# A decoder's first cross-attention: tokens normalised by ScalarE, and GpSimd work moved behind the router

## The chip, the cores and the metric

The kernel is one program on one core of a Trainium2 chip. The metric is the device time of one execution in microseconds. The core has five engines that this text names: TensorE (PE in the profile, its weight loads PEld), VectorE (DVE), ScalarE (ACT), GpSimd (POOL) and the queue that starts transfers (SP). Each works through its own list of instructions in order and waits for the others at semaphores.

## The reference

Two layers of a decoder on 16 sequences of 128 tokens with 128 values each, in 32 bits; each step works on layer-normalised tokens and adds its result to the stream x:

```python
x = x + _L0_attn_ref(_layernorm(x), ...)                 # 16 heads of 64
x = x + _L0_xattn_ref(_layernorm(x), ctx_1024, ctx_1024, mask, ...)   # 16 heads of 8, 120 keys
x = x + _L0_ffn_ref(_layernorm(x), Wr, W1, b1, W2, b2)   # router, 8 experts of 512, 512 tokens each
x = x + _L1_attn_ref(...)                                # 16 heads of 64
x = x + _L1_xattn_ref(ctx_1024, ctx_1024, _layernorm(x), ...)  # one head of 128
x = x + _L1_ffn_ref(...)                                 # router, 16 experts of 64, 4 for each token
def _layernorm(x, axis=-1, eps=1e-05):
    m = jnp.mean(x, axis=axis, keepdims=True)
    v = jnp.var(x, axis=axis, keepdims=True)
    return (x - m) / jnp.sqrt(v + eps)
```

In the first feed-forward step an expert takes the 512 tokens with the largest softmax scores for it; a bias b2 of the expert is added to each of its tokens, times the token's gate.

## The kernel before

The stream x lies in SBUF as the tile `X`: 128 partitions (token position) by 16 sequences of 128 columns. The six steps follow one another; in each, every engine has a function of its own. Most loop over the 16 sequences, two to an iteration, so that each tile has two copies.

**Normalising.** For each step VectorE sums up the statistics (`moments_vector`), GpSimd raises variance to the power -0.5 (`moments_pool`, line 232, tile `rstd`), in two parts: sequences 0 to 11, and 12 to 15. `normalise` (line 234) makes one sequence's tokens, (X - mean) * rstd, in one VectorE instruction at line 239. `mean` is a scalar for each partition; `rstd` is given as a second tensor of 128 columns that repeats one value.

**First cross-attention** (`cross0_*`, lines 730 to 1045). A slot is one sequence b, in four parts u = 0..3 of four heads each. In part u TensorE (`cross0_tensor`) writes scores to the bank `S[u % 2]` (mask at line 775, then three products at lines 80 to 82), transposes the probabilities of two parts ago (line 785), and multiplies them with the values (line 795). Between these lie one transposition of the tokens of b+1 (line 762, u = 0), their query projection (766, u = 1), the transposed inverse sums (803, u = 2) and the output of b-2 (808, 809, u = 0). VectorE (`cross0_vector`) takes the maxima of a part's scores (936), copies transposed probabilities (942), forms inverses (955, u = 1), then the tokens of b+2 (239, u = 1), then the low half of the query (950, u = 2), the division (962) and the output (967, 969). ScalarE (`cross0_scalar`) takes four exponentials for each part (863), the transposed tokens (870), the spread inverses (881), the query in two halves (875, 876), the inverse (888), a piece of W1's high half (923, u = 2) and the values (895, u = 3). TensorE's scores of part n wait until the exponentials of part n-2 are done, since both use one bank. GpSimd (`cross0_pool`) makes the block keys of sequence b+2 in slot b, two products of 1,920 columns (1011), as soon as line 923 of slot b is done, and then a piece of W1's low half (163). The block keys of sequences 0 and 1, a memset and two loads come ahead of its loop.

**Router and experts.** `router_*` goes over the sequences once more: VectorE's tokens (239), a transposition (1222), two copies by ScalarE (1243, 1244), the low half (1263), the product with the router's weights (1230) and the copy of the logits (1273). The tokens of sequence 3 wait for the second part of `rstd`. Then `route0_vector` forms the softmax over the experts (lines 1311 to 1316): row maximum, difference, exponential by ScalarE, sum, reciprocal, product. TensorE has begun the first expert (`up`, lines 80 to 82); between its second and third chunk it transposes the scores (1427), so it waits there for `score_ready`. From there the threshold of each expert is found bit by bit, VectorE and TensorE in turn, between the products of the experts.

**GpSimd beside them.** When x is complete (`stream_ready` at 3) and `rstd` is made, `route0_pool` forms b2 times the head mask (line 1363, 2,048 columns), and `split_attention1_pool` splits the values' weights of the second layer's attention into high and low halves (lines 159 and 163, two pieces). Their results are used behind the first group of experts and in the second layer.

Of the kernel before, what the change touches and what calls it, by code (L numbers as in the profile page):

```python
# [10 lines left out]
ALU = mybir.AluOpType  # L11
ACT = mybir.ActivationFunctionType
AX = mybir.AxisListType

B = 16
T = 128
D = 128
# [19 lines left out]
def need(eng, sem, value):  # L37

    if isinstance(value, int) and value <= 0:
        return  # L40
    eng.wait_ge(sem, value)
# [47 lines left out]
def known_first(b):  # L89
    return isinstance(b, int) and b == 0  # L90


def known_last(b):
    return isinstance(b, int) and b == B - 1
# [85 lines left out]
def loaded(eng, m, name):  # L180
    eng.wait_ge(m.ld[name], LOADED[name])
# [23 lines left out]
def part_columns(part):  # L205
    return (slice(0, EARLY), slice(EARLY, B))[part]
# [28 lines left out]
def normalise(v, m, k, b, dst):  # L235

    if isinstance(b, int) and b in (0, 3):
        v.wait_ge(m.rstd_ready, 2 * k + 1 + b // 3)
    return v.scalar_tensor_tensor(dst, m.X[:, bass.ds(b * D, D)], m.mean[:, bass.ds(b, 1)],  # L239
                                  m.rstd[:, bass.ds(b, 1)].to_broadcast([128, D]), ALU.subtract, ALU.mult)  # L240

# [477 lines left out]
def scale_bias(v, m, name, width):  # L721
# [5 lines left out]

CR_SEMS = ["xn_ready", "xT_in_psum", "xT_ready", "q_proj", "q_high", "q_ready", "kblk_ready", "vblk_ready",  # L730
           "scores_ready", "negmax_ready", "exp_done", "probsT_in_psum", "probsT_ready", "av_done",
           "inv_done", "inv_ready", "invT_in_psum", "invT_ready", "oT_ready", "out_done", "res_done"]

# [116 lines left out]
    return bass.ds(b * (E0 * F0 // B), E0 * F0 // B)  # L850


def cross0_scalar(act, m):
    s, t = m.cr, cr_tiles(m)

    def exps(b, p, u):
        n = U * b + u
        act.wait_ge(s["negmax_ready"], n + 1)
        need(act, s["probsT_in_psum"], n - 3)
        if u == 0:  # L860
            need(act, s["inv_done"], b - 1)
        for j in range(HU):
            ins = act.activation(t.P[u][:, j * KL:(j + 1) * KL], m.S[u % 2][:, j * KL:(j + 1) * KL], ACT.Exp,  # L863
                                 bias=t.negmax[u][:, j:j + 1],
                                 accum_out=t.total[p][:, HU * u + j:HU * u + j + 1])
        ins.then_inc(s["exp_done"], 1)

    def take_xT(b):
        act.wait_ge(s["xT_in_psum"], b + 1)
        act.activation(t.xT, m.PJ[0][:, 0:T], ACT.Copy).then_inc(s["xT_ready"], 1)  # L870

    def take_q(b, p):
        act.wait_ge(s["q_proj"], b + 1)
        bias, scale = m.w["x0bq"][:, 0:1], XHD ** -0.5
        act.activation(t.q[p], m.PJ[0][:, 0:T], ACT.Identity, bias=bias, scale=scale)
        act.activation(t.qT[p][0], m.PJ[0][:, 0:T], ACT.Identity, bias=bias, scale=scale).then_inc(s["q_high"], 1)

    def spread_inverse(b):
        act.wait_ge(s["inv_done"], b + 1)
        need(act, s["invT_in_psum"], b)  # L880
        act.activation(t.spread.rearrange("p (j u d) -> p u j d", j=HU, u=U),
                       t.inverse.rearrange("p (u j) -> p u j", u=U).unsqueeze(3).to_broadcast([128, U, HU, XHD]),
                       ACT.Copy).then_inc(s["inv_ready"], 1)

    def take_inverse(b):
        act.wait_ge(s["invT_in_psum"], b + 1)
        need(act, s["oT_ready"], b)
        act.activation(t.invT, m.MX[:, 0:T], ACT.Copy).then_inc(s["invT_ready"], 1)

    def place_values(b, p):  # L890
        need(act, s["av_done"], U * (b - 1))
        for u in range(U):
            own = t.Vblk[p].rearrange("k (u j c) -> k u j c", u=U, j=HU)[:, u, :, XHD * u:XHD * (u + 1)]
            heads = m.V01[0:KL, bass.ds(b * 2 * D + 32 * u, 32)].rearrange("k (j c) -> k j c", j=HU)
            ins = act.activation(own, heads, ACT.Copy)
        ins.then_inc(s["vblk_ready"], 1)

    loaded(act, m, "x0")
    act.preload_act_table(ACT.Exp)
    take_xT(0)  # L900
    act.wait_ge(m.bias_scaled, 1)
    take_q(0, 0)
    act.wait_ge(m.v01_taken, B // 2)
    act.wait_ge(m.zeroed, 1)
    place_values(0, 0)

    def slots(b, p):
        for u in range(U):
            exps(b, p, u)
            if u == 1 and not known_first(b):  # L910
                spread_inverse(b - 1)
            if u == 0 and not known_last(b):
                take_xT(b + 1)
            if u == 2 and not known_first(b):
                take_inverse(b - 1)
            if u == 1 and not known_last(b):
                take_q(b + 1, 1 - p)
            if u == 3 and not known_last(b):
                place_values(b + 1, 1 - p)
            if u == 2:  # L920
                if known_first(b):
                    loaded(act, m, "ffn0")
                act.activation(m.W1hi[:, w1_piece(b)], m.w["W1"][:, w1_piece(b)], ACT.Copy).then_inc(m.split_hi, 1)  # L923

    for_batches(act, slots)
    spread_inverse(B - 1)
    take_inverse(B - 1)


def cross0_vector(v, m):  # L930
    s, t = m.cr, cr_tiles(m)
# [9 lines left out]
        need(v, s["av_done"], n - 1)  # L941
        v.tensor_copy(t.PT[u % 2][0:KL, :], m.TP[u % 2][0:KL, :]).then_inc(s["probsT_ready"], 1)

    def tokens(b, p):
        need(v, s["xT_in_psum"], b - 1)
        normalise(v, m, 1, b, t.xn[p]).then_inc(s["xn_ready"], 1)

    def low_q(b, p):
        v.wait_ge(s["q_high"], b + 1)
        v.tensor_tensor(t.qT[p][1], t.q[p], t.qT[p][0], ALU.subtract).then_inc(s["q_ready"], 1)  # L950
# [19 lines left out]

    loaded(v, m, "x0")
    scale_bias(v, m, "x0bq", XHD)
    tokens(0, 0)
    tokens(1, 1)
    low_q(0, 0)

    def slots(b, p):
        for u in range(U):
            n = U * b + u
            maxima(b, u)  # L980
            if u == 3 and not known_first(b):
                divide(b - 1, 1 - p)
            if not (known_first(b) and u < 2):
                take_probsT(n - 2, (u - 2) % U)
            if u == 1 and not known_first(b):
                inverses(b - 1, 1 - p)
            if u == 1 and not (isinstance(b, int) and b + 2 >= B):
                tokens(b + 2, p)
            if u == 2 and not known_last(b):
                low_q(b + 1, 1 - p)  # L990
            if u == 1 and known_last(b):
                moments_vector(v, m, 2, 0)
            if u == 0 and not (isinstance(b, int) and b < 2):
                take_output(b - 2)
# [363 lines left out]
def route0_pool(po, m):  # L1358

    t = r0_tiles(m)  # L1360
    po.wait_ge(m.stream_ready, 3)
    loaded(po, m, "ffn0")
    po.tensor_tensor(t.b2sel.rearrange("p (b d) -> p b d", b=B), m.w["b2rep"][:, :].unsqueeze(1).to_broadcast([128, B, D]),
                     m.headmask.unsqueeze(2).to_broadcast([128, B, D]), ALU.mult).then_inc(m.r0["b2_ready"], 1)
# [381 lines left out]
def program(nc, a, out, scratch, layers=6):  # L1746
    with ExitStack() as ctx:
# [17 lines left out]
        def sems(prefix, names):  # L1765
# [50 lines left out]
                             "zeroed"))  # L1816
        m.cr = sems("cr", CR_SEMS)
        m.x1 = sems("x1", X1_SEMS)
# [168 lines left out]
```

## Time and profile before

| | |
|---|---|
| median of three runs | 1095.07 us (1078.03, 1095.07, 1097.09) |
| the profiled execution | 1080.3 us, its span 1078.4 us |
| busy in the span | PE 995.9, PEld 846.4, DVE 645.1, ACT 570.9, POOL 323.2 us |
| mean granted clock of TensorE | 0.96 |
| 0 to 268 us | first attention and set-up, PE 245.2 us busy |
| 268 to 428 us | first cross-attention: PE 141.2, DVE 128.4, ACT 120.9, POOL 111.2 us busy |
| 428 to 451 us | router |
| 451 to 662 us | experts of the first layer |
| 662 to 903, 903 to 943, 943 to 961, 961 to 1078 us | second attention, cross-attention, router, experts |
| line 239 in the 122 us from 283 to 405 us | 13 instructions, mean 2.363 us |
| GpSimd in the router | behind the product of line 1363: cast 0.67 us, difference 1.26 us, twice each, until 440.07 |
| variance (line 224) ends, GpSimd's line 232 starts | 431.48, 431.56 us |

The span runs from the first to the last instruction, so 1.9 us of the time lie around it. Busy time is the sum of instructions' durations; instructions of one engine can overlap at their ends. A clock of 1.00 is TensorE at 2.4 GHz, 0.50 is 1.2 GHz.

### The profile page before, as it was taken

The numbers are of one execution on the slowest core, as the hardware profiler recorded it, in microseconds if no ns is written. First come the engines' busy times: TensorE is split into PE (matmuls) and PEld (weight loads), VectorE is DVE, ScalarE is ACT, GpSimd is POOL, SyncE is SP. The second block draws the span as 40 slices with busy tenths as digits, with TensorE's granted clock in tenths as the row PEclk, the third lists the DMA queues.
The fourth block names the chain that finished last, engine by engine and source line by source line (L and its number), as shares of the span: only waits on it lengthen the run. The fifth ranks groups of instructions, "written<-read, shape, count | busy, mean of one in ns | idle before, by whom it ended". The sixth has DMA issues, their size and how long they took to land.

```text
span 1078.4 us, 28451 instructions
## 1 busy us (share of the span) xinstructions
PE 995.9 (92%) x10050; PEld 846.4 (78%) x10050; DVE 645.1 (60%) x1682; ACT 570.9 (53%) x2310; POOL 323.2 (30%) x231
## 2 busy tenths in 40 slices
PE   4999999998888898799999998899999998977998
PEld 3888888875666665599899998788888886756997
DVE  4777777776788887655611122566666666665433
ACT  2655656542777777444444443566555554543443
POOL 1323323236677784300000000232232236102332
PEclk9999999999899999599999999999999998958999
DMA  5222222233200000000000000000000001000000
GB/s 217 78 81 64 73 78 78 78 121 123 79 1 0 0 0 1 1 1 1 1 2 1 1 1 1 1 2 0 0 0 0 0 1 67 1 0 1 10 10 20
DMA packets 40031, 32.16 MB, mean 30 GB/s; under 512 B 34450, under 2 KB 35748, under 8 KB 39332
## 3 DMA queue, kind: packets, MB, share of 16 engines
q1 hardware_dynamic: 39364, 27.49, 8.1%
q0 software_dynamic: 608, 3.88, 1.0%
q8 instruction: 39, 0.64, 0.3%
q14 instruction: 20, 0.16, 0.0%
HBM read 21.92 MB, written 9.44 MB: 29 GB/s over the span
## 4 chain that ended last, share of the span: by engine, by line
PE 84%; DVE 6%; ACT 4%; issue 3%; POOL 1%; DMA 0%; DVEq 0%; ACTq 0%; SPq 0%; POOLq 0%
PE PJ L1399 11%; PE S L392 6%; PE PJ L372 6%; PE TP L404 6%; PE PJ L378 6%; PE MX L435 5%; PE S L80 3%; PE S L82 3%; PE S L81 3%; PE OV L1634 3%; PE OV L426 3%; PE OV L423 3%; PE PJ L80 2%; PE TP L80 2%; PE TP L81 2%
## 5 line engine op out<-in xcount | busy, mean ns | idle before, releaser
L500 ACT ACTIVATE arena<-S,small 128x128 f32<-128x128 f32 x512 | 180.9, 379 | 83.1 <-DVE small L586 83.1
L695 POOL TENSOR_TENSOR arena<-arena,small 128x512 f32<-128x512 f32 x128 | 133.1, 1040 | 304.6 <-DVE small L592 304.6
L1399 PEld LDWEIGHTS PJ<-W,arena 128*128 128x128 f32 x1024 | 122.7, 192 | 5.0 <-ACT arena L1466 0.3
L1399 PE MATMUL PJ<-W,arena 128*128 128x128 f32 x1024 | 123.2, 275 | 0.0
L586 DVE TENSOR_REDUCE small<-S 128x4 f32<-128x512 f32 x128 | 82.5, 686 | 56.8 <-PE S L392 56.8
L500 ACT ACTIVATION_READ_ACCUMULATOR arena<-S,small 128x1 f32 x512 | 111.9, 219 | 0.0
L232 POOL TENSOR_TENSOR rstd<-st,consts 128x12 f32<-128x12 f32 (+1 forms) x12 | 19.8, 1651 | 300.4 <-DVE st L224 300.4
L863 ACT ACTIVATE arena<-S,small 128x120 f32<-128x120 f32 x256 | 89.6, 377 | 35.0 <-DVE small L936 25.1
L1497 DVE SCALAR_TENSOR_TENSOR X<-PJ,arena,X 128x128 f32 (+1 forms) x96 | 27.0, 344 | 111.1 <-PE PJ L1399 111.1
L1466 ACT ACTIVATE arena<-S,b1T 128x512 f32<-128x512 f32 x64 | 43.8, 689 | 92.6 <-PE S L82 92.3
L522 ACT ACTIVATE arena<-PJ 128x512 f32<-128x512 f32 x64 | 38.3, 598 | 92.9 <-PE PJ L82 92.8
L598 DVE COPY arena<-TP 128x512 f32<-128x512 f32 x128 | 86.9, 679 | 0.2 <-PE TP L404 0.2
L392 PEld LDWEIGHTS S<-arena 64*128 64x128 f32 x1024 | 62.2, 187 | 23.6 <-issue 23.6
L392 PE MATMUL S<-arena 64*128 64x128 f32 x1024 | 74.4, 285 | 0.3 <-DVE arena L581 0.2
L372 PE MATMUL PJ<-XTs,wqkv 128*64 128x64 f32 x2048 | 72.1, 228 | 1.9 <-ACT arena L512 1.2
L372 PEld LDWEIGHTS PJ<-XTs,wqkv 128*64 128x64 f32 x2048 | 65.7, 142 | 8.6 <-issue 3.4
L404 PE MATMUL TP<-consts,arena 128*128 128x128 f32 x512 | 70.1, 280 | 0.2 <-POOL arena L695 0.2
L378 PE MATMUL PJ<-XTs,wqkv 128*128 128x128 f32 x512 | 68.3, 283 | 2.2 <-ACT arena L512 1.6
L239 DVE SCALAR_TENSOR_TENSOR xn<-X,mean,rstd 128x128 f32 (+1 forms) x80 | 65.2, 820 | 3.6 <-POOL rstd L232 3.6
L378 PEld LDWEIGHTS PJ<-XTs,wqkv 128*128 128x128 f32 x512 | 62.4, 196 | 5.8 <-ACT arena L512 4.8
L1011 POOL TENSOR_TENSOR Kblk_parts<-KT0hi,consts 128x1920 fp32r<-128x1920 f32 x16 | 54.3, 3396 | 38.2 <-ACT W1hi L923 35.8
L435 PE MATMUL MX<-w_o,arena 128*128 128x128 f32 x512 | 62.5, 275 | 0.8 <-DVE arena L607 0.8
(278 smaller groups left out, 2249.7 us busy)
## 6 DMA issues: line engine op xcount, KB each, us to landing
v_scratch<-arena SPq DMA_DIRECT2D x16, 512.0 KB, 2.6
arena<-v_scratch SPq DMA_DIRECT2D x16, 512.0 KB, 4.2
W<-in_W SPq DMA_DIRECT2D x2, 2048.0 KB, 10.4
wqkv<-in_wqkv POOLq DMA_DIRECT2D x1, 1536.0 KB, 6.8
W<-in_w13T POOLq DMA_DIRECT2D x1, 1152.0 KB, 5.9
X<-in_x SPq DMA_DIRECT2D x1, 1024.0 KB, 4.9
out<-X SPq DMA_DIRECT2D x4, 256.0 KB, 2.2
ctxT<-in_ctxT SPq DMA_DIRECT2D x1, 960.0 KB, 10.1
```

Of the source, the lines that this page charges most:

```text
L80: pe.matmul(out, lhsT[1], rhs[0], start=start, stop=False)
L372: ins = pe.matmul(bank[half * 64:half * 64 + 64, c * 64:c * 64 + 64], w[:, (2 * c + g) * 64:(2 * c + g) * 64 + 64], t.xT[p][:, half * 64:h ...
L378: ins = pe.matmul(bank[:, c * T:(c + 1) * T], w[:, chunk * 128:(chunk + 1) * 128], t.xT[p], start=True, stop=True)
L392: ins = pe.matmul(m.S[half][:, j * 128:(j + 1) * 128], t.Q[p][rows, pair], t.K[p][rows, pair], start=True, stop=True)
L404: ins = pe.transpose(m.TP[half][:, j * 128:(j + 1) * 128], t.P[u][:, j * 128:(j + 1) * 128], m.ident)
L435: ins = pe.matmul(m.MX[:, 0:D], t.OT[p][:, c * T:(c + 1) * T], m.w["w_o"][:, c * D:(c + 1) * D], start=(c == 0), stop=(c == 7))
L500: ins = act.activation(t.P[u][:, j * 128:(j + 1) * 128], m.S[u % 2][:, j * 128:(j + 1) * 128], ACT.Exp, bias=t.negmax[u][:, j:j + 1], accu ...
L586: v.tensor_reduce(t.negmax[u], m.S[u % 2][:, :].rearrange("p (j k) -> p j k", j=HU), AX.X, ALU.max, negate=True).then_inc(s["negmax_ready" ...
L598: v.tensor_copy(t.PT[u], m.TP[u % 2][:, :]).then_inc(s["probsT_ready"], 1)
L695: po.tensor_tensor(P, P, t.inverse[u].unsqueeze(2).to_broadcast([128, HU, 128]), ALU.mult)\
L863: ins = act.activation(t.P[u][:, j * KL:(j + 1) * KL], m.S[u % 2][:, j * KL:(j + 1) * KL], ACT.Exp, bias=t.negmax[u][:, j:j + 1], accum_ou ...
L1399: ins = pe.matmul(m.PJ[e % 2][:, i * D:(i + 1) * D], H[:, c * GT + i * T:c * GT + (i + 1) * T], m.w["W2"][:, (e * C0 + c) * D:(e * C0 + c ...
```

## The change

In `normalise` the instruction becomes a `tensor_scalar` with two scalars for each partition, mean and rstd, for all the steps that use it. In the first cross-attention alone the tokens go to ScalarE: one activation Identity with scale rstd and bias -mean * rstd, in part u = 1 of the slot behind the query's two copies. VectorE forms the bias in `st1` once for each of the two parts of the sequences (`cross0_shift_vector`). In `route0_pool` the wait is on the router's 16 copied logits in place of the complete stream; the splits stand behind it in GpSimd's list, so they begin later as well.

```diff
@@ normalise
-    return v.scalar_tensor_tensor(dst, m.X[:, bass.ds(b * D, D)], m.mean[:, bass.ds(b, 1)],
-                                  m.rstd[:, bass.ds(b, 1)].to_broadcast([128, D]), ALU.subtract, ALU.mult)
+    return v.tensor_scalar(dst, m.X[:, bass.ds(b * D, D)], m.mean[:, bass.ds(b, 1)], m.rstd[:, bass.ds(b, 1)],
+                           ALU.subtract, ALU.mult)
@@ new functions
+def cross0_shift_vector(v, m, part):
+    cols = part_columns(part)
+    v.wait_ge(m.rstd_ready, 3 + part)
+    v.scalar_tensor_tensor(m.st1[:, cols], m.mean[:, cols], -1.0, m.rstd[:, cols], ALU.mult, ALU.mult)\
+        .then_inc(m.cr["shift_ready"], 1)
+def cross0_tokens_scalar(act, m, b, p):
+    s, t = m.cr, cr_tiles(m)
+    if isinstance(b, int) and b in (0, 3):
+        act.wait_ge(s["shift_ready"], 1 + b // 3)
+    need(act, s["xT_in_psum"], b - 1)
+    act.activation(t.xn[p], m.X[:, bass.ds(b * D, D)], ACT.Identity, bias=m.st1[:, bass.ds(b, 1)],
+                   scale=m.rstd[:, bass.ds(b, 1)]).then_inc(s["xn_ready"], 1)
@@ cross0_scalar
     act.preload_act_table(ACT.Exp)
+    cross0_tokens_scalar(act, m, 0, 0)
+    cross0_tokens_scalar(act, m, 1, 1)
     take_xT(0)
...
                 take_q(b + 1, 1 - p)
+            if u == 1 and not (isinstance(b, int) and b + 2 >= B):
+                cross0_tokens_scalar(act, m, b + 2, p)
@@ cross0_vector
     scale_bias(v, m, "x0bq", XHD)
-    tokens(0, 0)
-    tokens(1, 1)
+    cross0_shift_vector(v, m, 0)
     low_q(0, 0)
...
-            if u == 1 and not (isinstance(b, int) and b + 2 >= B):
-                tokens(b + 2, p)
+            if u == 1 and known_first(b):
+                cross0_shift_vector(v, m, 1)
@@ route0_pool
-    po.wait_ge(m.stream_ready, 3)
+    po.wait_ge(m.rt["logits_ready"], B)
```

## Rows read from the trace of the kernel before

**Rows 1.** Timeline of one slot of the cross-attention: start, duration, engine, line.

```profile
341.83 3.40 POOL L1011 TENSOR_TENSOR Kblk_parts<-KT0lo,consts 128x1920 fp32r<-128x1920 f32 x1
343.32 0.38 PE L82 MATMUL S<-Kblk_parts,q_parts 128*128 128x480 f32 x1
343.01 2.36 DVE L239 SCALAR_TENSOR_TENSOR xn<-X,mean,rstd 128x128 f32 x1
345.30 0.64 DVE L936 TENSOR_REDUCE small<-S 128x4 f32<-128x480 f32 x1
346.06 0.36 ACT L863 ACTIVATE arena<-S,small 128x120 f32<-128x120 f32 x1 [1.41 <-PE TP L785]
347.67 0.37 PE L775 MATMUL S<-maskb,identb 128*128 x1 [0.65 <-ACT arena L863]
348.26 3.40 POOL L1011 TENSOR_TENSOR Kblk_parts<-KT0hi,consts 128x1920 fp32r<-128x1920 f32 x1 [2.29 <-ACT W1hi L923]
```

**Rows 2.** Timeline of the slot of sequence 14, which has no token work.

```profile
406.25 0.36 PE L775 MATMUL S<-maskb,identb 128*128 128x480 bf16 x1 [0.66 <-ACT arena L863]
412.54 0.39 ACT L876 ACTIVATE q_parts<-PJ,x0bq 128x128 fp32r<-128x128 f32 x1
412.79 0.39 ACT L863 ACTIVATE arena<-S,small 128x120 f32<-128x120 f32 x1
414.69 0.38 PE L775 MATMUL S<-maskb,identb 128*128 128x480 bf16 x1
```

**Rows 3.** Timeline, the query projection in the slots of sequences 1 and 14.

```profile
283.45 0.49 PE L766 MATMUL PJ<-XTs,x0Wq 128*128 128x128 f32 x2
410.73 0.49 PE L766 MATMUL PJ<-XTs,x0Wq 128*128 128x128 f32 x2
```

**Rows 4.** Timeline of the router, where GpSimd's product and splits meet the tokens.

```profile
432.55 3.60 POOL L1363 TENSOR_TENSOR arena<-b2rep,consts 128x2048 f32<-128x2048 f32 x1
432.69 3.60 DVE L239 SCALAR_TENSOR_TENSOR xn<-X,mean,rstd 128x128 f32<-128x128 f32 x1 [1.01 <-POOL rstd L232]
438.87 1.35 DVE L239 SCALAR_TENSOR_TENSOR xn<-X,mean,rstd 128x128 f32 x1
450.46 0.17 DVE L1273 COPY arena<-PJ 128x8 f32<-128x8 f32 x1 [0.29 <-PE PJ L1230]
```

**Rows 5.** Timeline, a VectorE sum of two SBUF inputs beside a GpSimd product.

```profile
231.89 1.04 POOL L695 TENSOR_TENSOR arena<-arena,small 128x512 f32<-128x512 f32 x1 [1.48 <-DVE small L592]
232.30 0.66 DVE L216 TENSOR_TENSOR mean<-stats 128x12 f32<-128x12 f32 x1
```

**Rows 6.** Timeline of the first steps behind the last logits.

```profile
450.98 0.29 DVE L1312 TENSOR_TENSOR arena<-arena,small 128x128 f32<-128x128 f32 x1
452.26 0.29 DVE L1316 TENSOR_TENSOR arena<-arena,small 128x128 f32<-128x128 f32 x1
453.42 0.42 PE L1427 MATMUL MX<-consts,arena 128*128 128x128 f32 x1
```

**Rows 7.** Stretches: length, busy PE, PEld, DVE, ACT, POOL (instructions), clock, DMA, GB/s.

```profile
428.00:456.00 28.00, 19.17 (x63) 14.74 (x62) 18.44 (x69) 10.67 (x37) 8.34 (x6) 0.51 0.00 1
456.00:516.00 60.00, 60.00 (x418) 54.93 (x418) 30.96 (x188) 24.11 (x36) 0.00 (x0) 1.00 0.00 1
```

**Rows 8.** Activations by form: line, shapes, count, busy us, mean ns.

```profile
L875 ACT ACTIVATE arena<-PJ,x0bq 128x128 f32<-128x128 f32 x16 | 6.0, 376 | 0.9 <-PE PJ L766 0.9
```

**Rows 9.** Timeline of the start of the cross-attention.

```profile
264.11 3.40 POOL L1011 TENSOR_TENSOR Kblk_parts<-KT0lo,consts 128x1920 fp32r<-128x1920 f32 x1
265.86 2.06 DVE L239 SCALAR_TENSOR_TENSOR xn<-X,mean,rstd 128x128 f32<-128x128 f32 x2
```

**Rows 10.** VectorE groups by form: a product with one pointer scalar, and the token form.

```profile
L1344 DVE TENSOR_SCALAR arena<-arena,small 128x128 f32<-128x128 f32 x1 | 0.3, 286 | 0.0
L239 DVE SCALAR_TENSOR_TENSOR arena<-X,mean,rstd 128x128 f32 x6 | 2.1, 348 | 0.0
```

**Rows 11.** The function table load of the cross-attention.

```profile
L899 ACT ACT_TABLE_LOAD x1 | 1.3, 1283 | 0.0
```

More of the change, by code:

```diff
@@ L723, in scale_bias @@
     v.tensor_scalar(m.w[name][:, 0:1], m.w[name][:, 0:1], width ** -0.5, None, ALU.mult).then_inc(m.bias_scaled, 1)
-CR_SEMS = ["xn_ready", "xT_in_psum", "xT_ready", "q_proj", "q_high", "q_ready", "kblk_ready", "vblk_ready",
+CR_SEMS = ["shift_ready", "xn_ready", "xT_in_psum", "xT_ready", "q_proj", "q_high", "q_ready", "kblk_ready", "vblk_ready",
            "scores_ready", "negmax_ready", "exp_done", "probsT_in_psum", "probsT_ready", "av_done",
@@ L942, in take_probsT @@
         v.tensor_copy(t.PT[u % 2][0:KL, :], m.TP[u % 2][0:KL, :]).then_inc(s["probsT_ready"], 1)
-    def tokens(b, p):
-        need(v, s["xT_in_psum"], b - 1)
-        normalise(v, m, 1, b, t.xn[p]).then_inc(s["xn_ready"], 1)
     def low_q(b, p):
```

## The prediction

> **What bounds the kernel now.** I began with busy time by stage. In both attention stages and the experts TensorE is busy nearly throughout, and the tokens, 0.35 us of VectorE a sequence, stand in VectorE's spare time, so the new form of line 239 earns nothing there. The edit can act in the first cross-attention, the routers and what follows the first router.
>
> Next I read the timeline of one slot [rows 1]. The scores of part 2 are complete at 343.32 + 0.38 = 343.70. Their maxima (936) begin only at 345.30, because the tokens in front of them on VectorE last from 343.01 to 345.37. That instruction has 0.35 us of work [rows 10]; it waited for GpSimd's product of 341.83 to 345.23 and ended 0.14 us behind it. The exponentials follow at 346.06, and the next slot's scores, which need their bank, at 347.67, 1.61 us later. The chain of waits has TensorE without a gap in the rest of the slot.
>
> The slot of sequence 14 has no tokens [rows 2]: a natural experiment. It takes 414.69 - 406.25 = 8.44 us, TensorE without a gap. From the projection in slot 1 to that in slot 14 [rows 3] are 410.73 - 283.45 = 127.28 us, 13 slots of 9.79 us.
>
> In the router [rows 4] the tokens of sequence 3 take 3.60 us beside GpSimd's b2 product of equal length, and those at 438.87 take 1.35 us beside a split. The last logits are copied at 450.46 + 0.17 = 450.63.
>
> **Part 1, tokens on ScalarE.** VectorE loses 2.36 us a slot, so the maxima can start at once. ScalarE gains one activation of 128 columns in front of part 2's exponentials. It has no row: pointer scale and SBUF source are new. The nearest is line 875 [rows 8], same size and pointer bias, 0.376 us. What counts is how far it pushes the next instruction. In [rows 2] line 876 lasts 0.39 but the exponentials start 0.25 behind its start. So the push is between 0.25 (that overlap) and 0.39 us (none, as long as line 876); I take 0.30.
>
> In the frame of slot 14, exponentials start 412.79 - 406.25 = 6.54 us into the slot. With the token 6.84, and scores of the next slot 1.61 later [rows 1], 8.45. TensorE's own work allows 8.44. The slot comes to 8.45, between 8.44 and 8.54; I take 8.47 for small slips. Gain 127.28 - 13 * 8.47 = **17.2 us**, between 16.3 and 17.6.
>
> The Trainium skill, in "VectorE: DVE Perf Modes", section "The TRN2 errata", speaks against the move: ScalarE pays 224 cycles before the columns for an SBUF source, 172 for PSUM. The difference at its 1.2 GHz is an estimated 0.04 us a token, which would make the push 0.34 and the slot 8.49, so the gain 16.9. No row here has this activation from SBUF.
>
> The new waits: a token waits for the transposition of the sequence before it, long done. GpSimd's cycle does not bind: it idles 2.29 us ahead of its block at 348.26 [rows 1] in a slot of 9.79, so 7.5 of work stand against 8.47. The keys made from 348.26 on are ready 6.75 later and used nearly two slots later. Line 950, VectorE's other instruction with two SBUF inputs, ends in the gap today; with the gap at 1 us it may wait up to 0.4 us for the block, which delays no maxima, since the scores of part 3 are complete only later. Without that cover it costs 0.4 a slot, 5 us in all.
>
> **Part 2, the bias vector and the start.** Today two tokens on VectorE wait for GpSimd's product until 267.51 [rows 9]. The vector has two SBUF inputs and waits there too; then come 0.17 us for it and the first activation, 0.38, against a token of 0.35 that ran at once. Cost **0.4 us**, between 0.2 and 0.6. The memset, loads and low query behind are shifted no further. The second vector waits for `rstd` part 2, finished 2 us before it is reached; 0.
>
> **Part 3, router.** GpSimd's product and both splits leave the router. The two long tokens lose 3.60 - 0.35 = 3.25 and 1.35 - 0.35 = 1.0 us; overlap at the restart gives some back, I take **4.0 us** gained, between 3.3 and 4.3.
>
> **Part 4, where the product goes.** It starts when the last logits are there, and there VectorE has its softmax: the difference (1312) starts 0.35 behind the copy's end, the product (1316) at 1.63, the scores' transposition on TensorE at 2.79 [rows 6]. Does an instruction as theirs wait for GpSimd? [Rows 5]: a sum of 12 columns with two SBUF inputs lasts 0.66 us and ends 0.03 behind GpSimd's product of 231.89 to 232.93. Yes. GpSimd follows VectorE's variance by 0.08 us in the router, so it is ahead of line 1312. So with t from the copy's end: b2 product 0.1 to 3.7; difference done 3.8; exponential, sum and reciprocal until 4.8; GpSimd's cast of 0.67 to 4.4 and first difference of 1.26 to 5.7, which blocks line 1316 until 5.8; transposition at 5.85 in place of 2.79. Cost **3.1 us**, between 0 and 3.3. The second split ends at 7.6 and delays the first bit's instructions by 0.5, hidden under two more chunks of `up`. From then on no GpSimd work is left. Queued behind the moved wait are only the splits and the next `rstd`, due over 190 us later; the bias product is due behind the eighth expert, over 60 us later. Neither costs anything. The moved step issues no transfer.
>
> The clock was 0.51 from 428 to 456 us and 1.00 behind it [rows 7]: it rose 5.3 us after TensorE had begun to work without a gap. The pause now falls in that stretch. If it does not matter, 0; if the 2.7 us before the pause do not count towards the rise, TensorE runs 2.7 more at half speed and loses 1.4. I take **0.7**.
>
> **Part 5, shorter tokens elsewhere.** A pointer `tensor_scalar` on 128 SBUF columns took 286 ns, the present form 348 [rows 10]: 0.06 us, or 0 if two pointers cost more. A router's chain passes one token for every two sequences, 8 in the second and 6 behind sequence 3 in the first, 14 * 0.06: **0.8 us** in both and the cross-attention of layer 2, between 0 and 1.5.
>
> The Trainium skill, "SBUF — State Buffer", section "Who interferes with whom", says this form may run in a two-port mode that excludes even a GpSimd instruction that only writes. No row shows a collision of that sort; by the page a token beside a short GpSimd write loses tenths of a us, within the slips above.
>
> **Sum.** -17.2 + 0.4 - 4.0 + 3.1 + 0.7 - 0.8 = -17.8 us. The durations are those of the profiled execution, 1080.3 us (span 1078.4 and 1.9 around it), so 1062.5, say 1063. That execution is 14.8 below the median shown and near the lowest run, 1078.03. From the median, the same sum gives 1095.1 - 17.8 = 1077.3; the sum does not explain the 17 us between the runs.
>
> **The rivals.**
> Forecast, 1063 (own range 1060 to 1067): chance 0.55.
> *GpSimd's product hides.* VectorE's difference gets in first, or TensorE's stall is covered; then the 3.8 of part 4 fall away: 1059. For it: the race at 0.1 against 0.35 us is narrow. Against: line 1316 would still meet it. Chance 0.12.
> *Another wait takes the place in the slot.* Line 950 behind GpSimd, or a ScalarE that is now busy 7.9 of 8.5 us and late for the bank, holds the slot at 9.1 us. Then 13 * 0.6 = 8 us are lost: 1071. For it: all four engines come within 1 us of the slot's length at once. Against: slot 14 ran at 8.44 with everything but 0.3 us of ScalarE. Chance 0.20.
> *The gain isn't there.* If the maxima were not what holds the slot, only the small terms remain: about 1080. [Rows 2] speak against it. Chance 0.06.
> *Slower.* ScalarE's tokens come between exponentials, and if Identity with two pointers needed another function table, two loads of 1.28 us [rows 11] a slot would stand ahead of part 2's exponentials: 6.54 + 0.30 + 2.57 + 1.61 = 11.02, 1.23 over today, 13 times: 1080.3 + 16 + 0.4 - 1.0 = 1096. The point from which it decides is a push of 9.79 - 1.61 - 6.54 = 1.64 us. Against: lines 875 and 876 are Identity between exponentials, and the stage shows one load. Chance 0.03; 0.04 is left for what I don't see.
>
> **Numbers.** The cases reach from 1059 to 1080; the bounds of part 4 and 5 add 2 below. With the runs' own spread (1077 for the same gain from the median) the range is 1057 to 1081. About 2% (22 us) is what a measurement of this kernel can tell from no change. Like against like, 17.8 us is 1.6% and within it, and only the first rival reaches 2%; against the median shown, 1063 would be 2.9% below, and I give a quarter to the forecast being measured that way. Faster 0.38, same 0.58, slower 0.04.
>
> **What would show it.** Line 936 of part 2 starting within 0.1 us of the scores' end; a slot of 8.4 to 8.5 us and the projections of slots 1 and 14 about 110 apart; no VectorE instruction over 0.7 us in the stage; one table load; the router some 18 us long; line 1312 at about 3.5 us and TensorE idle for 3 us ahead of 1427; the clock's rise later than 5.3 us behind the first expert product. I am wrong if the slots stay above 9 us, or if line 1312 keeps its 0.29 us.

## The result, and the profile after

The changed kernel has a median of 1063.84 us over five runs, the kernel before 1095.07 over five; like against like the ratio is **0.9855 [0.9841, 0.9869]**. Three of the five executions before and two of the five now (the profiled one of the changed kernel, 1081.71 us, among them) are about 17 us longer, as the second layer's cross-attention takes 57 us at a clock of 0.51 there and 39 in the profile of the kernel before, so the medians can't be set against each other, and the ratios and the times of the experiments leave such executions out.

The change is worth 1.45%, some 15.6 us, within the 2% that count as no change, where the sum said 17.8. The number forecast, 1063, is met, but not the gain: against the median shown, 1095.07, it would have been 32 us. The same source run again (e1) gave 1061.71 us and 0.9848 [0.9835, 0.9861]. The stages that are read below all lie ahead of the second layer's cross-attention.

**A slot.** The timeline of the changed kernel in the slot that [rows 1] show of the kernel before (start, duration, engine, line, and in brackets the engine's idle time ahead and its releaser):

```profile
337.09 0.37 PE L775 MATMUL S<-maskb,identb 128*128 x1
...
342.53 0.38 PE L82 MATMUL S<-Kblk_parts,q_parts 128*128 128x480 f32 x1
...
342.94 0.66 DVE L956 TENSOR_REDUCE small<-S 128x4 f32<-128x480 f32 x1 [0.64 <-PE S L82]
...
343.46 0.38 ACT L892 ACTIVATE q_parts<-PJ,x0bq 128x128 fp32r<-128x128 f32 x1
...
343.71 0.52 ACT L865 ACTIVATE xn<-X,st,rstd 128x128 f32 x1
...
344.09 0.38 ACT L879 ACTIVATE arena<-S,small 128x120 f32<-128x120 f32 x1
...
345.73 0.37 PE L775 MATMUL S<-maskb,identb 128*128 x1
...
346.33 3.40 POOL L1026 TENSOR_TENSOR Kblk_parts<-KT0hi,consts 128x1920 fp32r<-128x1920 f32 x1 [1.16 <-ACT W1hi L943]
```

The scores of part 2 are complete at 342.91 and their maxima (now line 956) begin at 342.94, not 1.6 us later. The 2.36 us that held them are gone. In ScalarE's list the token (865) begins 0.25 us behind line 892, and the exponentials (879) 0.38 behind the token. They begin 7.00 us into the slot that starts at 337.09, and the next slot at 345.73, 8.64 later. GpSimd still idles 1.16 us ahead of its block at 346.33. From the projection in slot 1 to that of slot 14 [rows 3] it is now

```profile
281.03 0.49 PE L766 MATMUL PJ<-XTs,x0Wq 128*128 128x128 f32 x2
...
393.47 0.49 PE L766 MATMUL PJ<-XTs,x0Wq 128*128 128x128 f32 x2
```

112.44 us, or 8.65 a slot: 14.8 us less than 127.28, not 17.2.

**The start.** The bias vector waits for GpSimd's product as its tokens did [rows 9], then ScalarE makes two tokens:

```profile
262.92 3.40 POOL L1026 TENSOR_TENSOR Kblk_parts<-KT0lo,consts 128x1920 fp32r<-128x1920 f32 x1
...
264.67 1.67 DVE L856 SCALAR_TENSOR_TENSOR st<-mean,rstd 128x12 f32<-128x12 f32 x1
...
266.38 0.88 ACT L865 ACTIVATE xn<-X,st,rstd 128x128 f32<-128x128 f32 x2 [12.46 <-DVE st L856]
...
267.68 0.49 PE L766 MATMUL PJ<-XTs,x0Wq 128*128 128x128 f32 x2 [0.37 <-ACT XTs L886]
```

From the last sum of the stream (line 613, at 264.08) to the first projection it is 3.60 us, where it was 3.20: the 0.4 of the forecast. In e1 it is 3.75.

**Behind the last logits** the timeline of the changed kernel has in place of [rows 6]

```profile
428.97 0.17 DVE L1288 COPY arena<-PJ 128x8 f32<-128x8 f32 x1 [0.29 <-PE PJ L1245]
...
429.22 3.61 POOL L1378 TENSOR_TENSOR arena<-b2rep,consts 128x2048 f32<-128x2048 f32 x1 [14.07 <-DVE arena L1288]
...
429.50 3.48 DVE L1327 TENSOR_TENSOR arena<-arena,small 128x128 f32<-128x128 f32 x1
...
433.96 0.97 DVE L1331 TENSOR_TENSOR arena<-arena,small 128x128 f32<-128x128 f32 x1
...
434.99 0.48 PE L1442 MATMUL MX<-consts,arena 128*128 128x128 f32 x1 [2.85 <-DVE arena L1331]
...
436.06 0.72 DVE L1339 TENSOR_TENSOR small<-small 128x1 uint32<-128x1 uint32 x1 [0.20 <-DVE arena L1335]
```

The copy of the logits ends at 429.14. GpSimd's product follows at once, line 1327 (1312 before) lasts 3.48 us in place of 0.29, line 1331 (1316) meets GpSimd's first difference, and the transposition comes at 434.99, 5.85 us behind the copy, against 2.79. TensorE stands still for 2.85 us. The clock in two stretches [rows 7]:

```profile
428.00:440.00 12.00, 8.58 (x24) 6.47 (x24) 8.27 (x21) 4.75 (x9) 7.38 (x5) 0.50 0.00 0
440.00:456.00 16.00, 16.00 (x114) 14.73 (x114) 7.66 (x48) 7.14 (x11) 0.00 (x0) 1.00 0.01 2
```

Before, it rose 5.3 us behind the first expert product. Now that product is at 429.24 and the rise at about 440, 11 us later, 2.85 of them TensorE's pause.

**The token form** elsewhere, by shape (columns: count, busy us, mean ns, idle):

```profile
L239 DVE TENSOR_SCALAR arena<-X,mean,rstd 128x128 f32 x6 | 2.1, 347 | 0.2
```

347 ns, where the old form took 348 [rows 10].

### The profile page after: what moved, and what is told of

Same layout as the page of the kernel before. It is cut to its first block, busy times and chain, and to the rows that moved or that the text cites. A ratio compares the mean times of both kernels' runs of the same rounds, so it can differ in the third digit from the quotient of the medians.

```text
span 1079.9 us, 28453 instructions
## 1 busy us (share of the span) xinstructions
PE 1010.0 (94%) x10050; PEld 860.6 (80%) x10050; DVE 620.0 (57%) x1668; ACT 576.5 (53%) x2326; POOL 323.1 (30%) x231
## 4 chain that ended last, share of the span: by engine, by line
PE 87%; DVE 5%; ACT 3%; issue 2%; POOL 1%; DMA 0%; ACTq 0%; DVEq 0%; SPq 0%; POOLq 0%
PE PJ L1414 11%; PE S L392 6%; PE PJ L372 6%; PE TP L404 6%; PE PJ L378 6%; PE MX L435 5%; PE S L80 3%; PE S L82 3%; PE S L81 3%; PE OV L1649 3%; PE OV L426 3%; PE OV L423 3%; PE PJ L80 2%; PE TP L80 2%; PE TP L785 2%
## 5 line engine op out<-in xcount | busy, mean ns | idle before, releaser
L500 ACT ACTIVATION_READ_ACCUMULATOR arena<-S,small 128x1 f32 x512 | 111.9, 218 | 0.0
L879 ACT ACTIVATE arena<-S,small 128x120 f32<-128x120 f32 x256 | 90.7, 397 | 15.1 <-DVE small L956 14.9
L581 DVE COPY arena<-PJ 128x512 f32<-128x512 f32 x64 | 55.1, 861 | 13.4 <-PE PJ L378 6.8
L879 ACT ACTIVATION_READ_ACCUMULATOR arena<-S,small 128x1 f32 x256 | 62.4, 244 | 0.0
```

What stands on the lines that cost most here:

```text
L500: ins = act.activation(t.P[u][:, j * 128:(j + 1) * 128], m.S[u % 2][:, j * 128:(j + 1) * 128], ACT.Exp, bias=t.negmax[u][:, j:j + 1], accu ...
```

## The experiments

Each ratio is against executions of the kernel before that were run beside the experiment; where the median and the ratio give different distances from e1, both are given. To read the experiments, one execution of each is cut into stages at four marks on TensorE: projections of slots 1 and 14 (line 766), the last logits' product, and the first transposition of the second layer's attention. Times in us, from the timeline of each:

| kernel | slots 1 to 14 | a slot | slot 14 to last logits | last logits to second attention |
|---|---|---|---|---|
| before | 127.28 | 9.79 | 39.09 | 223.01 |
| changed | 112.44 | 8.65 | 34.87 | 227.15 |
| e1, changed, again | 112.55 | 8.66 | 34.89 | 228.14 |
| e2, old wait | 112.54 | 8.66 | 38.80 | 222.30 |
| e3, moved wait alone | 127.83 | 9.83 | 35.05 | 226.51 |
| e4, token form alone | 126.90 | 9.76 | 38.97 | 223.14 |
| e5, VectorE's token in part 2 | 110.07 | 8.47 | 39.10 | 223.15 |
| e6, ScalarE's token in part 0 | 110.08 | 8.47 | 35.00 | 226.43 |
| e7, two tokens | 117.48 | 9.04 | 35.04 | 226.26 |
| e8, product in pieces | 112.55 | 8.66 | 35.86 | 221.86 |
| e9, e6 and e8 | 110.07 | 8.47 | 35.04 | 223.19 |
| e10, product behind the scores | 112.46 | 8.65 | 34.88 | 224.34 |

**e1: the changed kernel again.**

> The changed kernel once more, to have its trace at full clock in the second cross-attention and a second ratio. Theory: 15 to 16 us below the kernel before (ratio 0.985 to 0.986), a slot of the first cross-attention 8.65 us, the router 4.0 us shorter and the way from the last logits to the second bit 4.1 us longer. Rival: the slot of 8.65 and the late clock belong to that one trace; then the slot comes out at 8.45 and the ratio at 0.983.

Measured: 1061.71 us (1060.61 to 1064.82), 0.9848 [0.9835, 0.9861]. The gain is the same. Its stages sum up to the difference from the kernel before: 1.0 earlier at the last sum of the stream, 0.6 later from there to the first projection, 1.3 earlier in the ramp from that projection to the one of slot 1, slots -14.7, router -4.2, experts +5.1, the rest 0.0, together -15.5, which is the difference of the two spans (1078.45 and 1062.97).

The 1.0 and the 1.3 belong to no edit; they go with TensorE's granted clock. The ramp takes 15.0 or 15.1 us in the kernel before, e5 and e7, where the clock stays at 0.50 until about 279 us, and 13.4 to 13.8 in all the others, where it is at 1.00 by 275; e3 and e4, with the old slots, are among the others. One stretch of the ramp, before and in e1 (columns as in [rows 7]):

```profile
276.00:278.00 2.00, 2.00 (x9) 1.64 (x7) 0.80 (x2) 0.99 (x6) 0.00 (x0) 0.50 0.96 406
276.00:278.00 2.00, 1.58 (x16) 0.99 (x14) 2.00 (x5) 2.00 (x11) 0.00 (x0) 1.00 0.96 399
```

In the same way the last sum of the stream lies at 265.1 to 265.4 where the clock drops to 0.50 for some 3 us from about 237 or 238 on, as in the kernel before, and at 264.1 to 264.4 where it doesn't, as in the changed kernel, e1, e4, e8 and e9. Why it comes out one way or the other is not shown. So a time of this kernel has some 2 us in it that no edit made.

**e2: the wait of GpSimd put back.**

```diff
@@ route0_pool, in the changed kernel
-    po.wait_ge(m.rt["logits_ready"], B)
+    po.wait_ge(m.stream_ready, 3)
```

> The changed kernel with GpSimd's b2 product and splits back at their old place, behind the complete stream. Theory: the moved wait gains 4.0 us in the router and loses 3.1 us to the softmax behind GpSimd and 1.0 us to the late clock, so nothing: within 0.5 us of the changed kernel. Rival: the moved wait is a gain of its own of 3 to 4 us; then this kernel is 3 to 4 us slower than the changed one.

Measured: 1063.16 us, 0.9861 [0.9847, 0.9875], 1.4 us slower than e1, and as near to the 1063.84 above. The intervals overlap, so no difference is shown, and the rival's 3 to 4 us are out. The router takes its 3.9 us back, the stage behind it gives up 5.8. Moving the product shifts the same collision from the one place to the other.

**e3: that wait alone, in the kernel before.**

```diff
@@ route0_pool, in the kernel before
-    po.wait_ge(m.stream_ready, 3)
+    po.wait_ge(m.rt["logits_ready"], B)
```

> The kernel before with the moved wait alone. Theory: as before within 0.5 us (ratio 1.000), line 1312 at 3.5 us in place of 0.29. Rival: 3 to 4 us faster (ratio 0.997).

Measured: 1076.7 us, 0.9991 [0.9979, 1.0003]: the interval holds 1, so no change is shown, nor the rival's 3 to 4 us. The stages: router -4.0, experts +3.5. Line 1312 lasts 3.48 us in place of 0.29.

**e4: the token form alone, tokens still on VectorE.**

```diff
@@ normalise, in the kernel before
-    return v.scalar_tensor_tensor(dst, m.X[:, bass.ds(b * D, D)], m.mean[:, bass.ds(b, 1)],
-                                  m.rstd[:, bass.ds(b, 1)].to_broadcast([128, D]), ALU.subtract, ALU.mult)
+    return v.tensor_scalar(dst, m.X[:, bass.ds(b * D, D)], m.mean[:, bass.ds(b, 1)], m.rstd[:, bass.ds(b, 1)],
+                           ALU.subtract, ALU.mult)
```

> The kernel before with the tensor_scalar form of the tokens alone, in every stage; the first cross-attention keeps its tokens on VectorE. Theory: in the trace the new form takes 0.34 us, as the old, and it waits for GpSimd just as long; the ratio is 1.000 within 0.001 and line 239 keeps its 2.36 us in the first cross-attention. Rival, that the second input tensor is what makes it wait: the tokens take 0.34 us there, and the kernel is 13 to 17 us faster.

Measured: 1077.7 us, 0.9994 [0.9985, 1.0004]. VectorE's instructions of the slots by form (count, busy us, mean ns):

```profile
L239 DVE TENSOR_SCALAR xn<-X,mean,rstd 128x128 f32 x10 | 23.0, 2298 | 0.0
```

The form with one SBUF tensor and two scalars waits for GpSimd just as the form with two tensors did, 2.3 us, and saves nothing where it runs alone.

**e5: the tokens stay on VectorE, one part later.**

```diff
@@ cross0_vector, slots, in the kernel before
-            if u == 1 and not (isinstance(b, int) and b + 2 >= B):
-                tokens(b + 2, p)
             if u == 2 and not known_last(b):
                 low_q(b + 1, 1 - p)
+            if u == 2 and not (isinstance(b, int) and b + 2 >= B):
+                tokens(b + 2, p)
```

> The kernel before, with VectorE's tokens moved from part 1 to part 2 of the slot, behind the low query, where GpSimd is idle in the trace of before; nothing goes to ScalarE. Theory (what held the slot was the maxima behind a token instruction that waited for GpSimd): the slot falls from 9.79 to 8.5 to 8.7 us, and the kernel is 14 to 17 us faster, as much as by ScalarE. Rival (ScalarE's help is what counts, or the token now waits for GpSimd in part 2, since GpSimd's gap shrinks with the slot): the slot stays above 9.2 us, gain under 8 us.

Measured: 1063.29 us, 0.9855 [0.9833, 0.9876], the whole gain of the change without ScalarE. The timeline of e5:

```profile
338.27 0.38 PE L775 MATMUL S<-maskb,identb 128*128 x1
...
342.03 3.40 POOL L1011 TENSOR_TENSOR Kblk_parts<-KT0lo,consts 128x1920 fp32r<-128x1920 f32 x1
...
344.13 0.66 DVE L936 TENSOR_REDUCE small<-S 128x4 f32<-128x480 f32 x1 [0.64 <-PE S L82]
...
344.90 0.39 ACT L863 ACTIVATE arena<-S,small 128x120 f32<-128x120 f32 x1
...
345.30 0.28 DVE L950 TENSOR_TENSOR q_parts<-arena,q_parts 128x128 fp32r<-128x128 f32 x1
345.39 0.79 POOL L163 TENSOR_TENSOR W1lo<-W,W1hi  x1
...
345.50 0.82 DVE L239 SCALAR_TENSOR_TENSOR xn<-X,mean,rstd 128x128 f32 x1
...
346.25 0.65 DVE L936 TENSOR_REDUCE small<-S 128x4 f32<-128x480 f32 x1
...
346.73 0.38 PE L775 MATMUL S<-maskb,identb 128*128 x1
```

GpSimd's long product is over at 345.43. The maxima of part 2 (344.13) start as soon as their scores are there. The token (239) meets only the short split at 345.39 and lasts 0.82 us. Part 3's maxima behind it start at 346.25, 0.24 us after their scores are complete (346.01), and cost nothing: ScalarE comes to part 3's exponentials only at 346.92, behind its line 923. The slot runs from 338.27 to 346.73. What cost the slot was not VectorE's work, nor that the token is VectorE's, but that it stood ahead of part 2's maxima while GpSimd's product still had over 2 us to run.

**e6: ScalarE's token in part 0.**

```diff
@@ cross0_scalar, slots, in the changed kernel
             if u == 0 and not known_last(b):
                 take_xT(b + 1)
+            if u == 0 and not (isinstance(b, int) and b + 2 >= B):
+                cross0_tokens_scalar(act, m, b + 2, p)
...
-            if u == 1 and not (isinstance(b, int) and b + 2 >= B):
-                cross0_tokens_scalar(act, m, b + 2, p)
```

> The changed kernel with ScalarE's token in part 0 of the slot, behind the transposed tokens, where ScalarE idles 0.86 us for the maxima of part 1. Theory (the slot of 8.65 us is ScalarE's way to the exponentials of part 2, which the token pushes by 0.38): the slot falls to 8.44 to 8.52 us, the kernel is 1.7 to 2.7 us faster than the changed one. Rival (the slot is held by TensorE and the loop's own cost): no change within 0.5 us.

Measured: 1059.07 us, 0.9821 [0.9804, 0.9838], 2.6 below e1 (2.9 by the ratios). ScalarE's timeline in e6, with the start of the slot on TensorE at 337.31:

```profile
337.31 0.38 PE L775 MATMUL S<-maskb,identb 128*128 x1
...
340.57 0.29 ACT L886 ACTIVATE XTs<-PJ 128x128 f32<-128x128 f32 x1
340.72 0.51 ACT L865 ACTIVATE xn<-X,st,rstd 128x128 f32 x1
341.88 0.36 ACT L879 ACTIVATE arena<-S,small 128x120 f32<-128x120 f32 x1 [0.64 <-DVE small L956]
...
343.69 0.39 ACT L892 ACTIVATE q_parts<-PJ,x0bq 128x128 fp32r<-128x128 f32 x1
343.94 0.39 ACT L879 ACTIVATE arena<-S,small 128x120 f32<-128x120 f32 x1
```

The token lies where ScalarE waits for maxima anyway: it still idles 0.64 us behind it. Part 2's exponentials follow line 892 by 0.25 us, at 6.63 in the slot, and the slot is 8.47.

**e7: the token made twice.**

```diff
@@ cross0_scalar, slots, in the changed kernel
                 cross0_tokens_scalar(act, m, b + 2, p)
+                act.activation(m.arena[:, 14848:14976], m.X[:, bass.ds((b + 2) * D, D)], ACT.Identity,
+                               bias=m.st1[:, bass.ds(b + 2, 1)], scale=m.rstd[:, bass.ds(b + 2, 1)])
```

> The changed kernel with ScalarE's token activation done twice in each of the 14 slots, the second into columns that nobody reads. Theory: each slot is longer by the push of one more activation, 0.36 to 0.40 us, 8.65 to 9.03, and the kernel 4.5 to 5.3 us slower than the changed one. Rival (TensorE holds the slot and ScalarE has room): under 1 us slower.

Measured: 1067.4 us (1067.26 to 1069.23), 0.9899 [0.9881, 0.9918], 5.6 above e1 (5.5 by the ratios), a little more than was expected. Its ScalarE timeline:

```profile
340.41 0.52 ACT L865 ACTIVATE xn<-X,st,rstd 128x128 f32 x1
340.79 0.51 ACT L938 ACTIVATE arena<-X,st,rstd 128x128 f32 x1
341.18 0.38 ACT L879 ACTIVATE arena<-S,small 128x120 f32<-128x120 f32 x1
```

Each of the two pushes what follows by 0.38 or 0.39 us, and the slot grows from 8.66 to 9.04, by 0.38. So the slot follows part 2's exponentials one to one, and the push is measured by itself. The 13 slots make 4.9 of the 5.6 us between the two medians. The rest is within what the ramp alone varies: it takes 15.1 us in the profile of e7, 1.4 more than in that of e1.

**e8: GpSimd's product in 16 pieces between the experts' counts.**

```diff
@@ route0_pool, in the changed kernel
-    po.wait_ge(m.rt["logits_ready"], B)
...
-    po.tensor_tensor(t.b2sel.rearrange("p (b d) -> p b d", b=B), m.w["b2rep"][:, :].unsqueeze(1).to_broadcast([128, B, D]),
-                     m.headmask.unsqueeze(2).to_broadcast([128, B, D]), ALU.mult).then_inc(m.r0["b2_ready"], 1)
+    for b in range(B):
+        po.wait_ge(m.r0["counted"], b + 1)
+        po.tensor_tensor(t.b2sel[:, b * D:(b + 1) * D], m.w["b2rep"][:, :],
+                         m.headmask[:, b:b + 1].to_broadcast([128, D]), ALU.mult).then_inc(m.r0["b2_ready"], 1)
+    po.wait_ge(m.e0["add_done"], E0 + 2)
@@ in TensorE's list, the product with b2sel
-    pe.wait_ge(r["b2_ready"], 1)
+    pe.wait_ge(r["b2_ready"], B)
```

> The changed kernel with the b2 product in 16 pieces of 128 columns, each behind the count of one bit, and the splits behind the first group of experts. Theory: nothing of GpSimd meets the softmax, so the router's 4.0 us are kept: the scores' transposition 2.8 us behind the last logits, the clock's rise 5.3 us behind them, and the kernel 3.5 to 4.5 us faster than the changed one. Rival (the bits' chain is now held up, piece after piece): gain under 1.5 us, with VectorE's two-input steps of the bits at 0.4 us and more.

Measured: 1058.03 us, 0.981 [0.9793, 0.9826], 3.7 below e1 (4.1 by the ratios), as expected. The two profiles differ by more, 6.8 us in their spans, 6.3 of them behind the logits. The profiled execution of e1, 1064.82 us, is the longest of its five, 3.1 over their median, and part of the 6.3 is the clock: e9, with the same GpSimd work, has 223.19 in that stage, 1.3 more than e8. In both the clock rises at about 433.3, but in e8 that is 3.0 us behind the copy of the last logits, in e9 6.1. The router of e8 is 1.0 us longer than that of e1; its clock fell to 0.50 already 15.7 us behind the projection of slot 14, in e1 18.9 us. The timeline of e8 behind its last logits (copied by 430.32):

```profile
430.67 0.29 DVE L1327 TENSOR_TENSOR arena<-arena,small 128x128 f32<-128x128 f32 x1
...
431.95 0.29 DVE L1331 TENSOR_TENSOR arena<-arena,small 128x128 f32<-128x128 f32 x1
...
433.11 0.35 PE L1444 MATMUL MX<-consts,arena 128*128 128x128 f32 x1
...
434.76 0.40 POOL L1379 TENSOR_TENSOR arena<-b2rep,consts 128x128 f32<-128x128 f32 x1 [18.42 <-DVE arena L1340]
```

Lines 1327 and 1331 have their 0.29 us again and the transposition (here line 1444) comes 2.79 us behind the copy, as in [rows 6]. The pieces follow the counts, and lines 1339 and 1345 keep their 0.16 us, so the rival is out. The splits, behind the tenth `add_done`, cost nothing that shows.

**e9: e6 and e8 together.**

> The token of ScalarE in part 0 of the slot and the b2 product in pieces behind the counts of the bits, both together on the changed kernel. Theory (two separate places, the slots and the way from the last logits to the bits): the gains add, 2.6 + 3.9 = 6.5 us below the changed kernel, ratio to the kernel before 0.978 to 0.980. Rival (one eats the other, through the clock's rise or later work that was hidden): under 5 us, ratio above 0.980.

Measured: 1055.51 us (1054.8 to 1057.17), 0.9786 [0.9773, 0.98]. It is the fastest of all, 6.2 us below e1 (6.7 by the ratios), where e6 and e8 alone give 2.6 and 3.7: the gains add. It is 2.1% below the kernel before, with an interval that reaches just to 2%.

**e10: the whole product, but behind the scores.**

```diff
@@ route0_pool, in the changed kernel
-    po.wait_ge(m.rt["logits_ready"], B)
+    po.wait_ge(m.r0["score_ready"], 1)
```

> The changed kernel with the b2 product, whole, and the splits begun when the softmax is done in place of when the logits are there. Theory: the softmax is free again, so the scores' transposition lies 2.8 us behind the last logits; the first bit's two-input step waits for the product, which ends 5.7 us behind the logits, so the first bit's sum on TensorE comes about 1 us late; 2.5 to 3.5 us faster than the changed kernel. Rival (the bits' chain is as tight as the softmax): gain under 1 us.

Measured: 1059.1 us (1057.81 to 1064.05), 0.983 [0.9808, 0.9852], 2.6 below e1, 1.9 by the ratios, so at the lower edge of what was expected or just under it. The timeline of e10:

```profile
432.37 0.29 DVE L1331 TENSOR_TENSOR arena<-arena,small 128x128 f32<-128x128 f32 x1
...
432.74 3.61 POOL L1378 TENSOR_TENSOR arena<-b2rep,consts 128x2048 f32<-128x2048 f32 x1 [15.99 <-DVE arena L1331]
...
434.55 1.82 DVE L1339 TENSOR_TENSOR small<-small 128x1 uint32<-128x1 uint32 x1 [0.20 <-DVE arena L1335]
...
437.48 0.80 DVE L1345 TENSOR_TENSOR small<-small 128x1 f32<-128x1 f32 x1
...
438.32 0.52 DVE L1339 TENSOR_TENSOR small<-small 128x1 uint32<-128x1 uint32 x1
```

The product passes the softmax and meets the chain of bits behind it: the first line 1339 lasts 1.82 us, and the splits catch 1345 and the next 1339. These three last 2.66 us more than their 0.16 each, where the softmax in the changed kernel lost 3.06 until the transposition. Behind the logits it has 3.8 us less than e1 and 2.8 less than the changed kernel's own profile, of which the clock is a part (below). It is a smaller collision, not none.

## Why the prediction was right or wrong

**The reading of the bound was right**, with one slip: TensorE idles twice in the slot of [rows 1], 0.65 us for the bank at 347.67 and 0.55 us for VectorE's copy (942) at 346.60. Both stand behind the same wait on VectorE. That maxima behind a waiting token hold the slot is shown from two sides: with the token elsewhere on VectorE (e5) or on ScalarE (changed, e6) the wait goes, and with the new form alone (e4) it stays, with a slot of 9.76 us. The rival *the gain isn't there* is out.

**The step that failed is the size of part 1.** "I take 0.30" for the push and 8.47 for the slot; it is 8.65, also over its upper bound of 8.54, and the gain is 14.8 us in place of 17.2, under its lower bound of 16.3. Three things add up: a push of 0.38, a frame of 6.63 and not 6.54, and next scores 1.64 later, not 1.61.

*The push.* It is 0.38, measured by itself in e7. The overlap that the prediction preferred was right: line 892 lasts 0.38 and its successor starts 0.25 behind it, the token lasts 0.52 and its successor starts 0.38 behind it, so each overlaps what follows by 0.13 or 0.14. What was wrong is the token's duration, taken from line 875. The trace of the kernel before had the rows to do better, ScalarE by form:

```profile
L1243 ACT ACTIVATE XThi<-MX 128x128 f32 x12 | 3.3, 277 | 8.0 <-PE MX L1222 8.0
L875 ACT ACTIVATE arena<-PJ,x0bq 128x128 f32<-128x128 f32 x16 | 6.0, 376 | 0.9 <-PE PJ L766 0.9
L1355 ACT ACTIVATE arena<-arena 128x128 f32<-128x128 f32 x1 | 0.3, 309 | 1.5 <-DVE arena L1312 1.5
```

From PSUM without a pointer 277 ns, from PSUM with a pointer bias 376, from SBUF without a pointer 309 (an exponential). With one pointer more and the source in SBUF the estimate is 376 + 99 + 32 = 507 ns; the changed kernel has a mean of 515. No experiment took the two apart. The Trainium skill's rule ("VectorE: DVE Perf Modes", "The TRN2 errata", an SBUF source costs ScalarE more) pointed to 0.34 for the push and a gain of 16.9. The rows agree with the rule, 0.03 us where its estimate was 0.04. The larger part, 0.10, goes with the second pointer and stood in no term.

*The frame.* Slot 14 had its exponentials of part 2 at 6.54 us, but a looped slot has them at 6.63 where ScalarE makes no token (e5: 344.90 - 338.27) or makes it in its idle time (e6). That the 0.09 come from slot 14 standing outside the loop is read from the traces alone (its exponentials of part 1 are at 4.48, those of a looped slot at 4.57); no run tried it.

With 6.63 + 0.38 + 1.64 the slot is 8.65; with two tokens 9.03 (measured 9.04); with none 8.27, less than TensorE's own work, which then decides, at 8.47 in e5 and e6: there TensorE does not idle at all in the 13 slots, where it idles 0.12 us a slot in the changed kernel and 1.19 before. The natural experiment told truly what the wait costs, and not to a tenth of a microsecond where the next bound lies, and 13 slots multiply tenths.

**Part 2** was right: 0.4 in the changed kernel's profile, 0.6 in e1, both within its bounds. The second vector cost nothing that shows.

**Part 3** was right: -4.0 forecast; measured are -4.2 (changed and e1) and -4.0 (e3) from slot 14 to the last logits.

**Part 4.** The mechanism and the 3.1 us were right (the transposition 5.85 behind the copy, 3.06 later than before), so *GpSimd's product hides* is out. The clock's 0.7 was too small in its middle. The whole term, 3.8, is to be compared with the stage behind the logits: +4.1 in the changed kernel, +5.1 in e1, +3.5 in e3, +3.4 in e6 and +3.3 in e7. With 3.06 for the transposition that leaves 0.2 to 2.1, over the bound of 1.4 once. That this rest is the clock's is argued, not isolated by a run. What the rise does differs from run to run. In the changed kernel's profile it is late, at about 440. In e1 it came during the pause, earlier than the 5.3 us named as a sign, and was lost again, and so it was in e6 (e1 in stretches of 2 us, columns as in [rows 7]):

```profile
434.00:436.00 2.00, 0.15 (x2) 0.15 (x2) 1.58 (x5) 1.97 (x3) 1.92 (x3) 1.00 0.00 0
438.00:440.00 2.00, 1.91 (x6) 1.62 (x7) 1.06 (x9) 0.59 (x1) 0.00 (x0) 0.50 0.00 0
444.00:446.00 2.00, 2.00 (x17) 1.87 (x16) 0.95 (x6) 0.65 (x2) 0.00 (x0) 1.00 0.00 0
```

The clock was 1.00 while TensorE had 0.15 us of work, 0.50 when it worked again, and 1.00 from 444 on.

**Part 5 failed**: -0.8 forecast, 0 measured. The row taken, 286 ns for a pointer `tensor_scalar`, has the same source, SBUF, but one pointer and one operation; with two of each it is 347. The end of the range that was named, "0 if two pointers cost more", holds, though whether the pointer or the operation costs the 61 ns is not shown. Nor does the form save the wait for GpSimd (e4). The prediction had from the Trainium skill ("SBUF — State Buffer", "Who interferes with whom") that this form may run in a two-port mode; by the same section an instruction with one SBUF input outside such a mode would not wait. The 2.3 us of e4 agree with such a mode, but 347 ns show no gain in rate, and the two pointers lie in SBUF as well, so why it waits stays open.

*Another wait takes the place in the slot* had a chance of 0.20 at 9.1. Something of it is true: line 966 (950 before) does wait for GpSimd, and ScalarE is what holds the slot, not TensorE. But that costs 0.18 us a slot over the forecast, not 0.63, and e6 takes it away.

*Slower* is out: no table load stands in the slots of the changed kernel or of e1.

**The sum.** In e1 the steps named make -14.7 + 0.6 - 4.2 + 5.1 = -13.2 of the -15.5 us between the spans, where the forecast was -17.8. The rest is the 1.0 ahead of the stage and the 1.3 of the ramp, which go with the clock. That the time came out at 1063 is luck for the same reason: the sum was 2.2 too large against the 15.6 measured, and it was taken from an execution of 1080.3 us, 2.0 over the 1078.28 that 23 executions of the kernel before have as their median. The 2.9% that the prediction gave for 1063 against 1095, with a chance of a quarter to be measured that way, was no reading of the profile; like against like it said 1.6%, and 1.45% is measured. No measurable change had the highest chance, 0.58, and that is what came.

## What to carry to other kernels

Before an instruction is moved to another engine, ask what it waits for: here the same token on the same engine, one part later, gained the same 15 us, since GpSimd's long product was then over. A long GpSimd product is to be put where VectorE has nothing short and urgent with SBUF operands, or cut into pieces (16 of 0.40 us each in e8, for 3.7 us). Moving it whole from the router to behind the router gained 4 us and lost as many. On a loaded engine an added instruction belongs where that engine waits anyway (part 0, not part 1). A tenth of a microsecond in a loop's binding chain counts as often as the loop runs, so each operand of the new instruction (source, pointers) is to be priced from its own row. And a base taken from one profile is to be compared with other executions: here 2 us of clock were in it.

## What the runs showed of the hardware

A VectorE `tensor_scalar` of 128 columns from SBUF waits for GpSimd's running product like one with two tensors (2.3 us in e4), and so do instructions on two inputs of one integer column (1.82 us in e10) and on two tensors of 128 columns (3.48 us); maxima of 480 columns of PSUM (at 342.94 in the changed kernel) kept their 0.66 us beside GpSimd's product of 341.04 to 344.44. A ScalarE Identity of 128 columns from SBUF with scale and bias by pointer took 0.52 us and delayed its successor by 0.38. TensorE's clock was seen to rise in a pause of 2.85 us and to fall again when the work resumed (e1); beside the 3.06 us of the later transposition the stage lost 0.2 to 2.1 us more. In the ramp of the first cross-attention a clock of 0.50 until about 279 us in place of 275 or earlier goes with 1.2 to 1.7 us.
